# Seven block products in place of eight for gate and up, with down weights kept in memory between

**Trace summary.** The page is one execution under the profiler, slowest core; times in us unless marked ns, Lnnn a source line. Parts: engine busy times, 40 slices in busy tenths (PEclk is TensorE's granted clock), DMA queues, the critical chain, the costliest instruction groups (busy, mean ns, idle before and its releaser), DMA issues.

```text
span 1918.1 us, 26598 instructions
## 1 busy us (share of the span) xinstructions
PE 1817.2 (95%) x10192; PEld 1023.2 (53%) x10192; DVE 860.6 (45%) x1333; ACT 444.8 (23%) x676; POOL 391.6 (20%) x277
## 2 busy tenths in 40 slices
PE   5898999898999879999999999999999999999998
PEld 3666644586787634444454445444545444444443
DVE  7788541666888744434443443444343310111111
ACT  3222110544656522222222222222221200000000
POOL 0322377133333221111111111111111100000000
PEclk9999999999999989999999999999999999999999
DMA  9342561899999942121112111221211321221220
GB/s 313 112 132 75 152 188 33 157 211 242 232 248 230 217 94 46 35 59 36 44 35 60 36 44 40 55 44 35 55 38 41 112 102 54 103 103 68 86 103 22
DMA packets 298812, 196.10 MB, mean 102 GB/s; under 512 B 258368, under 2 KB 272768, under 8 KB 296580
## 3 DMA queue, kind: packets, MB, share of 16 engines
q1 hardware_dynamic: 292516, 192.19, 39.5%
q10 hardware_dynamic: 6240, 3.15, 0.6%
HBM read 105.11 MB, written 50.34 MB: 81 GB/s over the span
## 4 chain that ended last, share of the span: by engine, by line
PE 54%; issue 25%; DVE 6%; DMA 6%; SPq 6%; POOL 2%; ACT 1%; POOLq 0%; DVEq 0%; ACTq 0%
PE psum L1306 52%; SPq L1737 4%; DMA arena<-arena 3%; DMA arena<-in_x 1%; DVE arena L725 1%; POOL small L944 1%; PE psum L1517 1%; POOL arena L953 1%; PE psum L1535 1%; DMA x_parts_scratch<-arena 1%; DMA arena<-in_L_xattn_Wq 1%; DVE arena L832 1%; DVE arena L500 1%; DVE arena L406 0%; DVE logits L686 0%
## 5 line engine op out<-in xcount | busy, mean ns | idle before, releaser
L1306 PE MATMUL psum<-arena 128*128 128x448 f16 (+7 forms) x9404 | 1747.6, 347 | 52.1 <-DMA arena<-arena 22.8
L1306 PEld LDWEIGHTS psum<-arena 128*128 128x128 f16 (+3 forms) x9404 | 973.0, 107 | 807.5 <-issue 93.4
L1060 POOL TENSOR_TENSOR arena<-arena 128x1024 f16<-128x1024 f32 (+1 forms) x64 | 136.1, 2126 | 661.3 <-ACT arena L1248 661.3
L886 DVE SCALAR_TENSOR_TENSOR arena<-psum,small,arena 128x448 f32<-128x448 f32 x84 | 57.4, 684 | 413.0 <-PE psum L1306 413.0
L926 DVE SCALAR_TENSOR_TENSOR arena<-psum,small,arena 128x512 f32<-128x512 f32 x28 | 21.0, 751 | 327.4 <-PE psum L1306 327.4
L944 POOL TENSOR_TENSOR small<-small 112x1 f32<-112x1 f32 (+1 forms) x46 | 49.9, 1086 | 510.0 <-DVE small L387 510.0
L1248 ACT ACTIVATE arena<-arena 128x1024 f16<-128x1024 f32 (+1 forms) x65 | 68.7, 1057 | 275.9 <-DVE arena L872 275.9
L1261 ACT ACTIVATE arena<-arena 128x448 f16<-128x448 f32 (+1 forms) x88 | 50.7, 577 | 290.1 <-DVE arena L886 290.1
L892 DVE TENSOR_TENSOR arena<-arena 128x448 f16<-128x448 f32 (+1 forms) x88 | 55.0, 625 | 57.1 <-ACT arena L1261 57.1
L870 DVE TENSOR_TENSOR arena<-arena,psum 128x1024 f32<-128x1024 uint32 x65 | 79.4, 1221 | 2.6
L872 DVE TENSOR_TENSOR arena<-arena,psum 128x1024 f32<-128x1024 f32 x65 | 79.3, 1221 | 2.2
(11 more groups left out here) (189 smaller groups left out, 775.5 us busy)
## 6 DMA issues: line engine op xcount, KB each, us to landing
h_scratch<-arena SPq DMA_DIRECT2D x84, 224.0 KB, 2.7
arena<-h_scratch SPq DMA_DIRECT2D x13, 1376.0 KB, 6.0
arena<-in_ctx SPq DMA_DIRECT2D x32, 512.0 KB, 5.4
arena<-in_x SPq DMA_DIRECT2D x32, 448.0 KB, 5.7
x_scratch<-arena SPq DMA_DIRECT2D x32, 448.0 KB, 3.4
arena<-in_L_ffn_down_qweight SPq DMA_DIRECT2D x21, 512.0 KB
x_parts_scratch<-arena SPq DMA_DIRECT2D x16, 448.0 KB, 5.5
arena<-in_ctx SPq DMA_DIRECT2D x16, 448.0 KB
```

What stands on the lines that cost most here:

```text
L886: dve.scalar_tensor_tensor(h_f[0:n, :], up[0:n, :], sc_u[0:n, :], g_act[0:n, :], ALU.mult, ALU.mult).then_inc(s_hf, 1)
L1060: pool.tensor_tensor(dst[1], src, dst[0], ALU.subtract).then_inc(s_wl, 1)
L1306: mm = pe.matmul(out, a, r, start=(k == 0), stop=(k == len(pairs) - 1))
```

**Old kernel.**

- median of 3 runs: 1920.59 us (1917.93 to 1921.41)
- profiled execution, its own time: 1919.82 us
- its span in the trace: 1918.1 us
- mean granted TensorE clock: 0.989
- TensorE busy: 1817.2 us, 95%
- VectorE busy: 860.6 us, 45%
- ScalarE busy: 444.8 us, 23%
- GpSimd busy: 391.6 us, 20%

**Reference program.**

```python
x = _layernorm(x + self_attention(x))            # 16 x 112 rows of 1024, head width 256
x = _layernorm(x + cross_attention(x, ctx))      # 16 x 375 context rows of 1024
Wg, Wu, Wd = _dequant(gate), _dequant(up), _dequant(down)   # 4 bit, groups of 128 rows
h = silu(xf @ Wg) * (xf @ Wu)                    # 1792 x 1024 by 1024 x 2752, twice
x = _layernorm(x + h @ Wd)                       # 1792 x 2752 by 2752 x 1024
# _dequant: W[k, n] = scales[g_idx[k], n] * (w4[k, n] - (z4[g_idx[k], n] + 1))
```

**Patch.** Chunks 0 to 3 and the last keep the direct products. In chunks 4 to 20 the rows (two halves of 896), the 1024 inner columns (two halves) and the pair gate and up are taken as blocks of a two by two product, and the Winograd form of Strassen's scheme is used: seven products of sums of blocks for eight products of blocks. A product is now 4 x 3 matmuls of 448 columns, and a chunk has 2 x 7 of them, 168 matmuls for 192. VectorE takes the seven results together with seven additions for each half of 448 rows (and ScalarE one copy), and makes the four sums of weights (`weight_sums`) for each chunk; GpSimd makes the four sums of rows during chunks 0 to 3, in eight pairs of batches, two in a chunk (`row_sums`); ScalarE and VectorE split these and DMA transposes bring them to SBUF. The sums take the place of down weights there: 20 of the 22 chunks' down weights are stored to a scratch tensor as they are made, and come back in six pieces from the end of chunk 20 on, of 4, 3, 4, 3, 3 and 3 chunks, 0.5 MB a chunk. In the last chunk the spreading of the down scales moves from behind tile 1 to behind tile 3. Scaling factors change with the larger sums, by powers of two. Below, the core of the diff; the carving of SBUF, the semaphores and the calls in the early chunks are left out.

```diff
+        SUMS = KC * NT * 4
...
+        NWT = 14
+        wdt = [carve(at_rest + (1 - k) * SUMS // 2, [NWT // 2, 2, D], F16) for k in range(2)]
+        wdb = carve(at_x2t + 16 * D, [NI - 2 - NWT, 2, D], F16)
+        assert NWT * 4 * D <= SUMS and 16 * D + (NI - 2 - NWT) * 4 * D <= at_tab
+        WD_GROUPS = ((0, 4), (4, 7), (7, 11), (11, NWT), (NWT, NWT + 3), (NWT + 3, NI - 2))
...
+            def weight_sums(q, j):
+                part = [wf32[:, k * HALF:(k + 1) * HALF] for k in range(OPS)]
+                g1, g2, u1, u2, s1, s2, s4 = part
+                count = CM0 + 3 * (j - NP)
+                dve.wait_ge(s_wf, q)
+                dve.wait_ge(s_cmb, count + 1)
+                dve.tensor_tensor(s1, u1, u2, ALU.add).then_inc(s_cmb, 1)
+                dve.tensor_tensor(u1, g1, u1, ALU.subtract)
+                dve.wait_ge(s_cmb, count + 2)
+                dve.tensor_tensor(s2, s1, g1, ALU.subtract).then_inc(s_cmb, 1)
+                dve.wait_ge(s_cmb, count + 3)
+                dve.tensor_tensor(s4, g2, s2, ALU.subtract).then_inc(s_wf, 1)
...
+            def six(v, b, bank):
+                dve.wait_ge(s_cp, CP0 + v + 1)
+                product_in(v, 2)
+                dve.tensor_tensor(g_c, bank[1], g_a[b], ALU.add).then_inc(s_ad, 1)
+            def quarters_second(v, b, bank):
+                product_in(v, 4)
+                summed(v, 1)
+                dve.tensor_tensor(g_b, bank[3], g_c, ALU.add).then_inc(s_ad, 1)
+                dve.tensor_tensor(g_c, bank[2], g_c, ALU.add).then_inc(s_ad, 1)
+                summed(v, 2)
+                dve.tensor_tensor(g_d, bank[2], g_b, ALU.add).then_inc(s_ad, 1)
+                product_in(v, 5)
+                summed(v, 3)
+                dve.tensor_tensor(g_c, bank[0], g_c, ALU.add).then_inc(s_ad, 1)
+            def gate_first(v, b, bank):
+                product_in(v, 6)
+                dve.tensor_tensor(g_a[b], bank[1], g_a[b], ALU.add).then_inc(s_ad, 1)
+            def up_first(v, b, bank):
+                product_in(v, 7)
+                summed(v, 2)
+                dve.tensor_tensor(g_b, bank[2], g_b, ALU.add).then_inc(s_ad, 1)
+            def mixed_chunk(i, s, e):
+                q = 3 * i + 2
+                last = known(i, NI)
+                v = 2 * (i - NP)
+                bank = mixed_banks(s, 0)
+                dequant(q, 0, 1 - s, e + s)
+                six(v, 0, bank)
+                if not last:
+                    masked(q + 1, 1, 1 - s, e + s)
+                quarters_second(v, 0, bank)
+                if not last:
+                    scaled(q + 1, 1, s_cmb)
+                gate_first(v, 0, bank)
+                summed(v, 4)
+                hidden_f32(i, 0, g_d, g_c)
+                up_first(v, 0, bank)
+                hidden_lo(i, 0)
+                summed(v, 7)
+                hidden_f32(i, 1, g_b, g_a[0])
+                if not last:
+                    weight_sums(q + 1, i + 1)
+                hidden_lo(i, 1)
+                v, bank = v + 1, mixed_banks(s, 1)
+                six(v, 1, bank)
+                dequant(down_no(i), 2, s, i)
+                quarters_second(v, 1, bank)
+                gate_first(v, 1, bank)
+                summed(v, 4)
+                hidden_f32(i, 2, g_d, g_c)
+                hidden_lo(i, 2)
+                up_first(v, 1, bank)
+                summed(v, 7)
+                hidden_f32(i, 3, g_b, g_a[1])
+                hidden_lo(i, 3)
...
+            def row_sums(p):
+                (one1, one2), (two1, two2) = [
+                    [x[0:S, :].rearrange("p (q c) -> p q c", c=KC)[:, :, h * KC // 2:(h + 1) * KC // 2] for h in range(2)]
+                    for x in xab]
+                pool.wait_ge(s_tx, TX0 + 32 * (p + 1))
+                pool.tensor_tensor(two2, two2, two1, ALU.subtract).then_inc(s_tb, 1)
+                pool.tensor_tensor(two1, two1, one1, ALU.subtract).then_inc(s_tb, 1)
+                pool.wait_ge(s_tb, TB0 + 4 * p + 2)
+                pool.tensor_tensor(one1, two2, one1, ALU.add).then_inc(s_tb, 1)
+                pool.wait_ge(s_tb, TB0 + 4 * p + 3)
+                pool.tensor_tensor(one2, one2, one1, ALU.subtract).then_inc(s_tb, 1)
...
+            def sum_hi(p, i):
+                act.wait_ge(s_tb, TB0 + 4 * p + 4 - 2 * i)
+                if p:
+                    act.wait_ge(s_tt[i], TT0 + 16 * p)
+                act.activation(xabp[i][0:S, 0, :].rearrange("p (c q) -> p c q", c=KC),
+                               xab[i][0:S, :].rearrange("p (q c) -> p c q", c=KC), ACT.Identity,
+                               scale=XF).then_inc(s_th, 1)
+            def high_sums(q, s):
+                act.wait_ge(s_wf, q + 1)
+                high_of_operands(s, 4, OPS)
+                high_of_operands(s, 2, 4).then_inc(s_wh, 1)
...
+            def first_copied(i, v, b, bank):
+                act.wait_ge(s_pr, PR0 + 7 * v + 1)
+                act.wait_ge(s_hf, 4 * i + 2 * b)
+                act.activation(g_a[b], bank[0], ACT.Identity).then_inc(s_cp, 1)
+            def mixed_chunk(i, s, e):
+                q = 3 * i + 2
+                last = known(i, NI)
+                v = 2 * (i - NP)
+                first_copied(i, v, 0, mixed_banks(s, 0))
+                high_part(q, 1 - s, 0)
+                act.wait_ge(s_ad, AD0 + 7 * v + 5)
+                silu(0, g_c)
+                act.wait_ge(s_ad, AD0 + 7 * v + 6)
+                silu(1, g_a[0])
+                hidden_hi(i, 0)
+                hidden_hi(i, 1)
+                v = v + 1
+                first_copied(i, v, 1, mixed_banks(s, 1))
+                if not last:
+                    high_sums(q + 1, 1 - s)
+                high_part(down_no(i), s, 2, e)
+                act.wait_ge(s_ad, AD0 + 7 * v + 5)
+                silu(2, g_c)
+                act.wait_ge(s_ad, AD0 + 7 * v + 6)
+                silu(3, g_a[1])
+                hidden_hi(i, 2)
+                hidden_hi(i, 3)
...
-                    if t == (1 if joint else 2):
+                    if t == (3 if joint else 2):
                         gather_down(down_no(i), i)
+            WEIGHTS = dict(G1=0, G2=1, S3=2, U2=3, S1=4, S2=5, S4=6)
+            def rows_operand(name, a, c, b):
+                cols = slice(b * TG, (b + 1) * TG)
+                if name in ("X11", "X21", "X22"):
+                    k, t = "12".index(name[1]), "12".index(name[2])
+                    return x2t[:, a, k * KC // 2 + c, t * NF + b * TG:t * NF + (b + 1) * TG]
+                i, k = dict(T2=(0, 0), T4=(0, 1), T1=(1, 0), T3=(1, 1))[name]
+                return xsum[i][:, a, k * KC // 2 + c, cols]
+            def seventh(out, s, weights, rows_, b):
+                at = 4 * WEIGHTS[weights]
+                product(out, [(wgu[s][:, at + c, w, :], rows_operand(rows_, a, c, b))
+                              for c in range(KC // 2) for w, a in PASSES]).then_inc(s_pr, 1)
+            def mixed_chunk(i, s, e):
+                last = known(i, NI)
+                for b in range(2):
+                    v = 2 * (i - NP) + b
+                    bank = mixed_banks(s, b)
+                    if b == 0:
+                        pe.wait_ge(s_wl, 3 * i)
+                    else:
+                        for k in range(2):
+                            pe.wait_ge(s_tt[k], TT0 + 8 * NB)
+                    pe.wait_ge(s_ad, AD0 + 7 * v - 5)
+                    seventh(bank[0], s, "G1", "X11", b)
+                    if b == 0:
+                        if last:
+                            gather_last(3 * i + 2, 1 - s, e + s)
+                        else:
+                            gather_gu(3 * i + 2, 0, 1 - s, e + s)
+                        pe.wait_ge(s_wl, 3 * i + 1)
+                    pe.wait_ge(s_ad, AD0 + 7 * v - 2)
+                    seventh(bank[1], s, "S2", "T2", b)
+                    if b == 1:
+                        gather_down(down_no(i), i)
+                    pe.wait_ge(s_ad, AD0 + 7 * v - 1)
+                    seventh(bank[2], s, "S1", "T1", b)
+                    pe.wait_ge(s_ad, AD0 + 7 * v)
+                    seventh(bank[3], s, "S3", "T3", b)
+                    if b == 0 and not last:
+                        gather_gu(3 * i + 3, 1, 1 - s, e + s)
+                    pe.wait_ge(s_cp, CP0 + v + 1)
+                    seventh(bank[0], s, "S4", "X22", b)
+                    pe.wait_ge(s_ad, AD0 + 7 * v + 1)
+                    seventh(bank[1], s, "G2", "X21", b)
+                    pe.wait_ge(s_ad, AD0 + 7 * v + 4)
+                    seventh(bank[2], s, "U2", "T4", b)
...
-                    product(bk[2 * s + c], [(ht[s][:, i, a, :], wd[:, i, w, cols])
-                                            for i in range(NI - 1) for w, a in PASSES]
-                            + [(ht[s][:, NI - 1, 0, :], wd[:, NI - 1, w, cols]) for w in range(2)]).then_inc(s_d, 1)
+                    for i in range(NI):
+                        for k, (lo, hi) in enumerate(WD_GROUPS):
```

(146 more changed lines are left out.)

271 lines of the change are left out of this document (175 added, 96 removed).

**Effect.** The kernel now needs 2.4% less time.

The kernel after takes 1872.99 us (median of 4 runs, 1871.68 to 1876.49), the one before 1920.82 us (median of 4): a ratio of 0.9757, with a 95% interval of 0.974 to 0.9774. The profiled execution took 1873.89 us, its span is 1872.2 us. The prediction was 1857 us with a range of 1843 to 1876: the time lies inside, near its upper end.

The account below looks back on a forecast made before the run. The prediction took TensorE's queue to bound the chunks, with VectorE keeping up. It summed 1920.6 - 79 + 8 + 1.5 + 8 - 2.6 = 1856.5 us, predicting 1857 us, with 1843 to 1876 holding it 8 times in 10.

Parts of the forecast that it names:

- VectorE's queue in the chunks: In each of 17 chunks, VectorE's in-order work of 27 us in 33.4 makes TensorE wait 0.5 us, 8 us in all.
- The strongest way to a slower kernel: VectorE's order makes TensorE wait mid-chunk, 5.5 us a chunk; with the down weights' wait about 1935 us; chance of slower 0.03.
- the row sums have 150 us and idle engines, and should cost nothing: Making the row sums ahead of the new loop was claimed to add 0 us.
- 1.5 us for the entry to the new loop: At the new loop's start, TensorE waits once for a hidden value, 1.5 us.
- 8 us of waiting for the down weights: At the down products, 8.4 MB at about 400 GB/s lands late, 8 us of waiting in several short stops.
- 2.6 us given back by the moved spreading: In the last chunk, spreading the down scales later saves 2.64 us.
- the issue of the second piece: Second load of down weights, queued behind stores of the last chunk's first half, starts about 15 us into its 19.
- the two joints: Entry to the new loop and start of the down products: 1.5 us, and 8 us less 2.6 us.
- the main term: Removing 24 of 192 matmuls in each of 17 chunks saves 4.63 us a chunk, 79 us in all.

**Why the prediction held, and where its terms were off.**

**The main cause.** The kernel is faster because TensorE's queue bounds it in the 17 chunks of gate and up, and each has 168 matmuls of 448 columns where it had 192. With the 24 matmuls put back and all else as in the change, the kernel took 1948.9 us against 1873.0 us: 76 us for 408 matmuls, 0.19 us each. A chunk fell from 37.84 to 33.4 us. The prediction took 79 us off for them, from 48 matmuls in 9.26 us, and this step was right: the 17 chunks became 73.5 us shorter, with some 3 us of waiting in them and 1.6 us of slower matmuls at their start.

**VectorE's queue in the chunks.** The prediction estimated 27 us of work in a chunk of 33.4 us, and booked 0.5 us of waiting a chunk, 8 us in all, since the weight sums end about when TensorE wants the down scales spread. Measured are 25.2 us of work; the sums end at 1191.6 us and the spreading starts at 1191.7 us, so the place was right, but it costs 0.1 to 0.2 us a chunk, some 3 us. That term was too large. The strongest way to a slower kernel, VectorE holding up every chunk, did not happen. (Its price was also added up wrongly: 5.5 us a chunk alone make 1935 us, and with the down weights' wait, less the moved spreading, some 1940 us.)

**The step that failed: "the row sums have 150 us and idle engines, and should cost nothing", with 1.5 us for the entry to the new loop.** Measured are 14.9 us between chunk 0 and chunk 4, and 1.6 us more of slower matmuls behind the last wait. By share of busy time there was room, but VectorE executes in order, and TensorE's next spreading waits for operations that stand behind the splitting of the sums. Two things lengthened that queue. The low part of a row sum is read with a stride and takes 2.0 us undisturbed where the data's own order takes 1.2 us; and while GpSimd makes its sums, VectorE's operations on SBUF wait: a mask of 1.22 us took 2.29 us, and the splitting had a median of 3.2 us. TensorE waited 3.4, 4.2 and 3.5 us for VectorE. With the low parts in the data's order the stretch was 8.7 us shorter and the kernel took 1865.9 us; with GpSimd's row sums left out it was 10.4 us shorter (1860.9 us); with both 11.5 us shorter (1861.0 us). These are single traces, and where nothing was changed the stretch varied by 2 us (136.1 to 138.2 us), so their order among each other is not settled; that each alone removes most of the 14.9 us, and both together far less than 19.1 us, is. Both act on the same waits. The entry to the loop keeps 3.4 us in the end, not 1.5, and 1.4 us of slower matmuls behind it: there GpSimd splits the first sums of weights for 6.7 us, which holds VectorE's splitting of a hidden value (2.03 us for 0.62) and the mask of the down weights (2.61 us for 0.75), and ScalarE's silu of the last tile stands behind those weights. This last chain is read from the trace, and it stood in every run; none took it away.

**The term that was mis-sized: 8 us of waiting for the down weights, less 2.6 us given back by the moved spreading.** The 2.64 us came back, and the stops between the pieces were 7.1 us, near the 8 us. But the net loss was 13.8 us, not 5.4. The prediction put the issue of the second piece 15 us into the last chunk; it was 22 us, because the stores of 112 KB that it waits for took 8.0 us to land, issued behind 3.5 MB of loads, where the same stores took 3.1 us in the kernel before. So the first row tile was late as well, 4.8 us, which had no term at all. And the matmuls behind the waits ran at the lower clock: 33 of them took 11.1 us where 0.213 us each make 7.0 us. With the tile freed from that store, the loads ran without a gap, yet the first half of the output columns ended only 2.8 us sooner and the kernel took 1867.6 us; executions with this phase untouched differed by 3.5 us among themselves, so what the store costs is not settled, only that it is the smaller part. With half the bytes and the same order the half ended 11.9 us sooner, and the kernel took 1858.7 us; some 2.5 us of that can be the store, which landed sooner as well. The volume, 10.5 MB at about 410 GB/s, is the larger cause.

In sum the prediction expected 64 us, with 71 from the chunks; measured are 46 to 48 us, with 73.5 from the chunks and 28.7 given back at the two joints, where it had 6.9. The range held because the main term, read from a stage in which TensorE never rested, was right, and because the range was wide enough for the joints: they were booked 22 us too low, and the waiting booked too high in the chunks made up for a part of that. The 1857 us themselves were missed by 16 us.

**What to carry to other kernels.**

Where an engine is busy without a gap, work taken from its queue is worth nearly its full duration (here 73.5 us of 79), and the price is found at the joints: the set-up ahead of the new loop and the first use behind it. "There is room on an idle engine" has to be asked of the queue, not of the share: what stands behind the new operation in order, and which other engine's operations does it hold up? And when memory is freed by a round trip, count the bytes that must come back in the time that is open for them, and what small transfer with a waiter stands behind them.

**What the runs showed of the hardware.**

- **GpSimd and VectorE exclude each other on SBUF.** VectorE's timeline in the kernel after, at the entry to the new loop, and GpSimd's:

```profile
857.80 2.03 DVE L983 TENSOR_TENSOR arena<-arena 128x448 f16<-128x448 f32 x1 [0.77 <-ACT arena L1498]
859.75 2.61 DVE L930 TENSOR_SCALAR arena<-arena,small 128x1024 uint32<-128x1024 uint32 x1
862.47 1.22 DVE L943 TENSOR_TENSOR arena<-arena,psum 128x1024 f32<-128x1024 uint32 x1
```

```profile
855.14 6.68 POOL L1253 TENSOR_TENSOR arena<-arena 128x1536 f16<-128x1536 f32 x2 [5.02 <-ACT arena L1475]
862.03 1.46 POOL L1281 TENSOR_TENSOR arena<-arena 112x512 f32<-112x512 f32 x1 [0.22 <-DMA arena<-x_scratch]
```

  GpSimd's pair ends at 861.82 us, VectorE's 0.75 us operation at 862.36 us. The operation with one input in PSUM keeps its 1.22 us beside GpSimd's next one. The Trainium skill says in "SBUF — State Buffer", section "SBUF: two separate sides", that the port pair the two share is an exclusive lock, held for a whole instruction, against GpSimd for VectorE operations in a two-port mode, and for those with two SBUF inputs while GpSimd's reads SBUF. By that rule the trace agrees for the operations with two SBUF inputs, and for the one that reads PSUM, which is not held; no view shows in which mode the 0.75 us operation ran.
- **A stride costs VectorE and ScalarE.** Reading 1024 float32 columns with 32 bytes between neighbours took VectorE 2.00 us and not 1.22, and ScalarE 2.06 us (L1515), where its splits in the data's order take 1.06 us (L1483). The Trainium skill's page "SBUF — State Buffer", section "Door 1: The DMA port swizzle", says that an access which crosses to a new 16-byte line pays a penalty; the trace agrees.
- **A small transfer behind large ones.** The stores of 112 KB of the last chunk's first half landed 8.0 us after their issue, which came behind the issue of 3.5 MB of loads; the same stores took 3.1 us in the kernel before. Those of its second half, behind three more pieces, took 14.0 us, and 2.4 us before.
- **Waits can cost twice.** TensorE's granted clock fell after the waits of 3 to 5 us: over 1460 to 1480 us its mean was 0.80, between the levels of 1.2 GHz (0.5) and 2.4 GHz (1.0). The slower matmuls cost 4.1 us there, beside 11.9 us of waiting. It is not so behind every wait: behind one of 3.55 us, in the run with half the bytes, 48 matmuls took their usual 9.25 us, and behind one of 1.94 us, with the low parts in the data's order, too.
